# Choosing the experts per group of four tiles, and the second attention spread over all expert groups, in a two-layer kernel on one core

### What does this kernel compute?

```python
xn = layernorm(x)
s = gated_linear_attention(xn)              # layer 0: 4 heads, chunks of 64
g = silu(experts(xn, top 2 of 8))
x = x + s * g
xn = layernorm(x)
s = causal_softmax_attention(xn)            # layer 1: 16 heads of 8
g = silu(experts(xn, top 2 of 16))          # tanh * cos(softplus), rms norm
x = x + s * g
```

```python
topv, topi = top_k(xn @ router.T + bias, 2)
weights = softmax(topv)      # layer 0: softmax over all experts, top 2, renormalized
```

### Which lines change?

`choose` handles 4 tiles instead of 16 and is called after every group, so 8 times in a layer instead of 2; its chain of instructions is the same, on a quarter of the width. All who waited for the second call wait for the eighth. Beside experts 1, 76 of the 84 eighths are divided over the 21 steps, and the last 8 (t = 17) come behind the last step. The old rule gave 4 to each step; the new one gives 4 to steps 0 to 12 and 3 to steps 13 to 20.

```diff
             do["ffn1_begin"]()
-            done, left = 60, 84
+            done, left = 60, 76
             for g in range(21):
                 do["ffn1"](g, 0)
                 do["ffn1"](g, 1)
                 n = min(4, -(-left // (21 - g)))
                 mha(done, done + (n + 1) // 2)
                 do["ffn1"](g, 2)
                 mha(done + (n + 1) // 2, done + n)
                 done, left = done + n, left - n
+            mha(done, 144)
...
-                eng.wait_ge(*chosen[l].at(1))
+                eng.wait_ge(*chosen[l].at(NG - 1))
...
-                eng.wait_ge(*chosen[0].at(h, 5))
+                eng.wait_ge(*chosen[0].at(4 * h + 3, 5))
...
-                    if h % 4 == 3:
-                        choose(l, h // 4)
+                    choose(l, h)

             def choose(l, h):

-                E, C, Z = EXPERTS[l], chosen[l], 16 * EXPERTS[l]
-                sh = [128, 16, E]
+                E, C, Z = EXPERTS[l], chosen[l], 4 * EXPERTS[l]
+                sh = [128, 4, E]
...
-                ix = RS[l]["ix"][:, 0:16]
+                ix = RS[l]["ix"][:, 0:4]
...
-                tsh = slice(16 * h, 16 * h + 16)
+                tsh = slice(4 * h, 4 * h + 4)
                 rv = bc(rev[l], 1, sh)
-                eng.wait_ge(*l_moved.at(8 * l + 4 * h + 3))
+                eng.wait_ge(*l_moved.at(8 * l + h))
```

### What did one profiled run look like?

The page is one execution under the profiler, slowest core; times in us unless marked ns, Lnnn a source line. Parts: engine busy times, 40 slices in busy tenths (PEclk is TensorE's granted clock), DMA queues, the critical chain, the costliest instruction groups (busy, mean ns, idle before and its releaser), DMA issues.

```text
span 1175.8 us, 23607 instructions
## 1 busy us (share of the span) xinstructions
PE 848.2 (72%) x8916; PEld 634.0 (54%) x8916; DVE 649.8 (55%) x1112; ACT 628.1 (53%) x1093; POOL 473.1 (40%) x486
## 2 busy tenths in 40 slices
PE   5735678999999882597924019989999999997410
PEld 3424557888888771354612005566666766666310
DVE  7564336776774323966571006766666656663345
ACT  5443337777775312464510005677887777787522
POOL 3076542233432444520017750014545444545535
PEclk9666678999999996677865558999999999988755
DMA  9511111011011114200004111201111110110052
GB/s 324 189 52 51 52 37 47 20 36 32 28 36 33 53 40 129 58 1 2 1 2 162 52 36 55 68 24 38 33 33 29 33 33 29 38 31 17 18 152 72
DMA packets 62366, 63.92 MB, mean 54 GB/s; under 512 B 7378, under 2 KB 52322, under 8 KB 62132
## 3 DMA queue, kind: packets, MB, share of 16 engines
q1 hardware_dynamic: 53300, 43.99, 12.7%
q0 software_dynamic: 8960, 18.43, 4.8%
HBM read 31.84 MB, written 30.55 MB: 53 GB/s over the span
## 4 chain that ended last, share of the span: by engine, by line
PE 45%; ACT 14%; DVE 12%; another core or an unknown queue 12%; issue 9%; POOL 4%; DMA 2%; SPq 1%; POOLq 0%; ACTq 0%; DVEq 0%
PE bank L440 4%; PE bank L655 4%; PE bank L592 3%; POOL ys L1709 3%; PE bank L594 3%; ACT L803 2%; PE bank L480 2%; PE bank L606 2%; ACT arena L1109 2%; PE bank L681 2%; PE bank L593 2%; PE bank L708 2%; PE bank L720 2%; PE bank L678 2%
## 5 line engine op out<-in xcount | busy, mean ns | idle before, releaser
L1709 POOL DMA_INDIRECT ys<-arena x152 | 163.4, 1075 | 189.3 <-DVE arena L1471 86.0
L1109 ACT ACTIVATE arena<-bank 128x512 f32<-128x512 f32 x192 | 101.5, 596 | 100.7 <-remote 66.9
L1693 POOL DMA_INDIRECT xs<-arena x128 | 128.1, 1000 | 62.2 <-issue 37.1
L1579 DVE TENSOR_REDUCE arena<-bank 128x2 bf16<-128x512 f32 (+1 forms) x192 | 119.9, 682 | 57.0 <-remote 43.6
L592 PE MATMUL bank<-arena 128*128 128x128 bf16 x608 | 134.8, 229 | 11.0 <-DVE arena L1452 5.8
L594 PE MATMUL bank<-arena 128*128 128x128 bf16 x608 | 134.0, 229 | 0.5 <-issue 0.5
L593 PE MATMUL bank<-arena 128*128 128x128 bf16 x608 | 131.4, 224 | 1.4 <-issue 1.3
L803 ACT ACT_TABLE_LOAD x70 | 89.8, 1283 | 1.3
L440 PE MATMUL bank<-arena 128*128 128x256 f32 x256 | 71.0, 436 | 19.1 <-DVE arena L1358 15.4
L1749 POOL TENSOR_TENSOR arena<-arena 128x1024 f32<-128x1024 f32 x20 | 46.8, 2342 | 91.0 <-ACT arena L1024 91.0
L592 PEld LDWEIGHTS bank<-arena 128*128 x608 | 61.3, 101 | 27.9 <-issue 16.5
(11 more groups left out here) (213 smaller groups left out, 2063.1 us busy)
## 6 DMA issues: line engine op xcount, KB each, us to landing
xs<-arena SPq DMA_DIRECT2D x19, 516.0 KB, 8.6
arena<-xs SPq DMA_DIRECT2D x38, 258.0 KB, 2.8
arena<-ys SPq DMA_DIRECT2D x32, 256.0 KB, 5.1
arena<-in_MF SPq DMA_DIRECT2D x8, 512.0 KB
ys<-arena POOLq DMA_INDIRECT x152
arena<-in_x SPq DMA_DIRECT2D x8, 256.0 KB, 5.4
arena<-in_W SPq DMA_DIRECT2D x8, 256.0 KB
xs<-arena POOLq DMA_INDIRECT x128
```

The costliest lines, as they stand in the source:

```text
L1109: act(PT[kt_][:, i, gs[0]:gs[0] + len(gs), :], bank_of["s2", b, n, i][:, :].rearrange("p (g q) -> p g q", q=w), ACT.Exp, scale=8 ** -0.5). ...
L1579: red(negM[b % 2][:, u, 32 * i + gs[0]:32 * i + gs[0] + len(gs)], kv_, op=ALU.max, negate=True).then_inc(m_max.sem, 1)
L1693: eng.indirect_dma_start(xs[l][:, :], bass.IndirectOffsetOnAxis(ap=slot_i[l][:, m:m + 1], axis=0), xrow[:, t, :], None).then_inc(rows_move ...
L1709: eng.indirect_dma_start(ys[l][:, :], bass.IndirectOffsetOnAxis(ap=yid[g % 4][:, j:j + 1], axis=0), y[:, 128 * j:128 * j + 128], None).the ...
```

### How long did it take before?

| | us |
|---|---|
| time, median of 3 runs | 1175.78 |
| lowest and highest of the 3 | 1166.01, 1177.55 |
| profiled execution, its own time | 1177.7 |
| its span in the trace | 1175.8 |
| TensorE matmul busy | 848.2 (72%) |
| VectorE busy | 649.8 (55%) |
| ScalarE busy | 628.1 (53%) |
| GpSimd busy | 473.1 (40%) |
| mean granted TensorE clock | 0.83 |

### What was predicted before the run?

Routing was taken to wait for VectorE's last choice at each normalizing loop's end, with mostly TensorE the limit beside experts 1. The sum 1175.8 + 1.5 - 5.6 - 4 gave 1167.7, say 1168 us, range 1155 to 1181.

### What happened to the run time?

Change in run time: +0.43%.

| | before | after |
|---|---|---|
| time, median of 39 runs each (us) | 1177.59 | 1183.2 |
| lowest and highest (us) | 1165.99, 1192.12 | 1170.27, 1190.09 |
| profiled execution, its own time (us) | 1177.7 | 1176.62 |
| its span in the trace (us) | 1175.8 | 1174.7 |

The ratio after to before is 1.0043, 95% interval 1.0024 to 1.0063: the change costs 0.43%, some 5 us.

What follows compares the result with a forecast made beforehand.

Steps and rivals of the forecast that it cites:

- Size of the calls: The choice on VectorE: at a quarter of the width, some 3.3 us a call in layer 1 and 3.0 in layer 0.
- What goes away directly before routing: Ends of the normalizing loops, where routing waits for the last choice: 3.6 us saved in layer 1, 1.7 in layer 0.
- Growth of layer 0's loop: Layer 0's normalizing loop: little slack on VectorE, six later choices eat idle time, first two delay normalization; 3 us of growth.
- The sum: Whole kernel: 1175.8 + 1.5 (layer 0) - 5.6 (layer 1) - 4 (beside experts 1) = 1167.7 us.
- Layer 1's loop: Layer 1's normalizing loop: 7 us off, 4 more off with the clock, 9 added for seven short calls.
- the 9: Layer 1's loop: seven short calls cost 1 to 2 us each where VectorE's idle time doesn't hide them, together 9 us.
- the first two terms: Layer 1's loop: 7 us off as the call holding up the attention's maxima disappears, 4 off as the clock returns.
- the 4 us from the clock: Layer 1's loop behind the old first choice: the clock was 0.53 there, and its return gives 4 us.
- The idea that a call costs more than itself through the clock: Layer 1's loop: removing the wide call saves its 7 us and some microseconds more with the clock, taken as 4.
- the sentence on the other side: Both layers' loops: short choices before the maxima stall TensorE 3 us each at low clock, ending at about 1184 us.
- The new division: Beside experts 1: six eighths taken out give 6 to 10 us back, steps 19 and 20 take three each; net -4.
- The term of one eighth: Beside experts 1, steps 13 to 18: one eighth less each, worth up to 1.7 us, less in the drain.

### Why was the prediction wrong?

**The outcome and its main cause.** The forecast was 8 us faster; the kernel is 0.43% (5 us) slower. The main cause is the choice per group of 4 in layer 1: alone, with layer 0's choice and the division of the attention left as before, it made the kernel 0.76% slower (0.44 to 1.09). Its calls stand in VectorE's order between the logits and the attention's maxima, so TensorE waits behind the calls of the first, second, fourth and sixth group, and in the profile of after the granted clock of TensorE fell to 0.50 at each of these. There the stretch from first to last logits grew from 96.5 to 107.4 us, and the shorter last call gave back 3.6.

**Size of the calls: right.** An estimated 3.3 us in layer 1 and 3.0 in layer 0; measured 3.3 and 2.7. A quarter of the width halved the time of a plain instruction (0.42 to 0.22 us) and took the strided one from 1.30 to 0.45. The Trainium skill, page "VectorE: DVE Perf Modes", section on the TRN2 errata, says that a VectorE instruction pays a fixed latency, so that many small tiles pay it each; this trace agrees, 8 x 3.3 us against 2 x 7.0.

**What goes away directly before routing: right.** Forecast 3.6 and 1.7 us; from the last logits to the scan it fell by 3.6 in layer 1 (10.0 to 6.4) and by 1.6 in layer 0 (11.0 to 9.4).

**Growth of layer 0's loop: mis-sized.** Taken as 3 us, "a little slack" eaten; measured 6.3. VectorE runs without a pause from the first logits to the last call. Seven calls of 2.7 us stand ahead of the last logits in place of one of 4.7, and there were only some 7 us of idle time to take them (6.8 between the fifth and the last logits). The slots came 4.7 us later than in the profile of before; against three traces of the same chip with the old choice in layer 0 it is 4.7 to 7.3. What of this reaches the end stays open: alone it was worth +0.13% (-0.15 to +0.41). (The sum carried a net of +1.5 for layer 0, though its own terms, 3 less 1.7, give 1.3.)

**Layer 1's loop: the step that failed.** The prediction took 7 us off because the wide call inside the loop disappears, 4 more because the clock would come back with it, and added 9 for the seven short calls ("1 to 2 us each"), net -2. The term that failed is the 9. With no call inside the loop at all (the wide one moved behind it) first to last logits took 81.5 us, 15 less than before, so the first two terms were, if anything, too small. With the seven short calls it took 107.4 us in the profile of after, 107.1 with the choice per 4 in layer 1 alone, and 100.2 with the choice in both layers and the old division. So the seven calls cost 19 to 26 us and not 9. (The trace without a call is of another chip, and with the old choice the loop took 96.5 to 98.0 us in three traces, so these sizes are good to 1 or 2 us.)

In the profile of after, against the loop without a call, the 26 us lie so: 7.3 behind the first two calls, 11.4 behind the fourth group's, 7.2 behind the sixth group's. The first two cost about their full length of 3.3 us each: VectorE had 1.6 and 3.9 us of idle time in these stretches before, but behind the maxima that TensorE waits for, where it hides nothing. The fourth group's call still stops TensorE for 2.8 us, so that the next stretch runs at 0.70 and the 4 us from the clock never came. The sixth group's call leaves TensorE idle for only 0.8 us, at a point where before it had none. In two of three profiles the clock fell some 3 us after this gap began, which turned 21.0 us of work into 28.2. In the third it stayed at 1.00, and there the loop and what follows it up to routing took 106.6 us, no more than before. In the five traces without a call in this place the clock stayed at 1.00 as well. That so short a gap is what brings the fall down is thus likely and not proved.

The idea that a call costs more than itself through the clock was in the prediction and is right: the one wide call of 7 us, taken out, gave 15. It was applied to the call that went and not to the seven that came, although the sentence on the other side named just this stall, with 1184 us. That this is close to the 1183.2 that came out is partly luck: it had stalls of 3 us behind every call and in both layers, and the gain of the division is in the measured time too.

The Trainium skill, page "TensorE: Matmul & The Clock Gate", section on what is actually happening, states that the gate halves TensorE's clock after idleness and that its window runs free of the kernel, so the moment of a change varies from run to run. That the same idle time led to a fall in two traces and not in the third agrees with the second statement. With the first they agree less well: TensorE's idle time ahead of the fall was two gaps of 0.66 and 0.16 us in an otherwise busy stretch. No run here shows the window itself.

**The new division: right in kind.** Forecast -4 us. With the division alone the products came 6.9 us sooner relative to the first and the last store came 2.1 later behind the last product, 4.8 us net in the trace; timed, 0.18% faster, with an interval from 0.48% faster to 0.13% slower. The term of one eighth holds for steps 13 to 18 on the chip of these traces: 1.3 to 1.4 us off a period, forecast up to 1.7. What the three eighths of step 19 cost is open: its period is 12.4 us in place of 11.0, but so it is in some traces with the old division. The tail of 2.1 us was not in the sum: step 20 now holds three eighths of t = 16, with second scores, ahead of ScalarE's last move of results, where it held eighths with projections only, and the store behind this move waits for it for 7.0 us in place of 4.95.

**The sum.** The parts alone give 0.76 + 0.13 - 0.18 = 0.71%; the whole measured 0.43% (0.24 to 0.63). The choice in both layers measured 1.13% (0.66 to 1.61) where its parts give 0.89. Within the intervals all of this agrees. Whether the new division is worth more in the presence of the changed choice is not settled.

### What carries over to other kernels?

Cutting a serial chain of small instructions into early parts shortens only the last part; each part's fixed cost is paid on the engine, in a place where something else may wait behind it. Before a call is put inside a loop, ask who waits behind it on that engine, and not only how idle the engine is (VectorE was busy for 60 of this loop's 96.5 us). Where that is TensorE, price the wait together with the clock behind it: here one call of 7 us, with a wait of 6.3, cost 15, and with waits of 0.8 us in sum 7 us went in two executions of three. Idle time of VectorE that lies behind what TensorE waits for hides nothing of a call in front of it. A change whose parts are worth 2 to 9 us in 1180 is read stage by stage and by runs of its parts; the span of one profiled execution pointed the wrong way here.

### What did the runs show of the hardware?

Two waits of TensorE, 0.66 and 0.16 us and 0.4 apart, after more than 5 us at full clock, were followed by a fall of the granted clock from 1.00 to 0.50 in two profiles of three; five profiles without these waits showed no fall there. The same 166 matmuls took 18.3 us at a mean clock of 0.70 and 13.2 us at 1.00. Executions of one kernel on one chip differ by over 10 us, and such falls can be a part of that, which no run here separates: in a stretch that nobody changed, from layer 0's slots to its experts, six traces of one chip lie between 118.7 and 125.4 us, and two of another at 128.8 and 129.2.
